# A fused cross-attention and feed-forward block: who reads half of W_proj, eight banks for the last up tiles, and a new order at the end

**Profile.** How to read it: one execution, slowest core, us unless ns; L and a number is a source line. 1 busy time by engine, 2 the same in 40 slices (tenths; PEclk the granted TensorE clock), 3 DMA queues, 4 the chain that set the end, 5 groups by cost and what they waited for, 6 DMA issues and landing times.

```text
span 186.2 us, 3384 instructions
## 1 busy us (share of the span) xinstructions
PE 174.6 (94%) x1239; PEld 131.7 (71%) x1239; DVE 132.0 (71%) x281; ACT 122.2 (66%) x219; POOL 81.0 (44%) x110
## 2 busy tenths in 40 slices
PE   6999889899969999999999999999999999889991
PEld 4786545657748947967789749768789369667991
DVE  1769999962788939655999668748996387735424
ACT  2262669778999878163898875355998641369631
POOL 3519888479560691265262900590718003500000
PEclk9999999999999999999999999999999999999997
DMA  5999000000510000100000001010000000000003
GB/s 169 251 338 314 10 0 5 2 0 2 166 63 0 0 4 0 56 28 32 0 2 4 0 0 58 2 53 5 4 0 0 0 32 28 30 28 4 0 0 113
DMA packets 10026, 8.38 MB, mean 45 GB/s; under 512 B 3181, under 2 KB 9738, under 8 KB 10010
## 3 DMA queue, kind: packets, MB, share of 16 engines
q1 hardware_dynamic: 9554, 8.03, 13.9%
q10 hardware_dynamic: 456, 0.14, 0.3%
HBM read 6.07 MB, written 2.10 MB: 44 GB/s over the span
## 4 chain that ended last, share of the span: by engine, by line
PE 71%; DVE 16%; ACT 5%; issue 2%; DMA 2%; POOL 1%; ACTq 1%; DVEq 0%; POOLq 0%
PE ps L1108 18%; PE ps L1086 8%; PE ps L1090 7%; PE ps L1036 6%; PE ps L1062 5%; PE ps L909 5%; PE ps L1025 4%; PE ps L1045 3%; PE ps L1099 3%; DVE shifted L702 3%; DVE row_max L708 3%; PE ps L1052 3%; PE ps L900 2%; DMA bias_rows<-in_L_ffn_b_fc 2%; PE ps L1076 2%
## 5 line engine op out<-in xcount | busy, mean ns | idle before, releaser
L320 POOL TENSOR_TENSOR shifted<-shifted,row_max 128x512 f32<-128x512 f32 x32 | 32.8, 1045 | 32.5 <-DVE row_max L708 32.5
L1108 PE MATMUL ps<-wprojT,h_hi 128*128 128x288 f32 x128 | 36.2, 307 | 0.0
L1108 PE MATMUL ps<-wprojT,h_lo 128*128 128x288 f32 x128 | 34.6, 295 | 0.0
L748 DVE TENSOR_TENSOR h_lo<-ps,h_hi 128x512 fp32r<-128x512 f32 x32 | 22.1, 691 | 8.6 <-ACT h_hi L519 8.6
L514 ACT ACTIVATE ps<-ps,bias_cols,wscale 128x512 f32<-128x512 f32 x32 | 23.9, 747 | 5.2 <-PE ps L1099 5.2
L1108 PEld LDWEIGHTS ps<-wprojT,h_hi 128*128 128x128 f32 x128 | 24.1, 188 | 0.3
L1108 PEld LDWEIGHTS ps<-wprojT,h_lo 128*128 128x128 f32 x128 | 24.1, 188 | 0.2
L435 ACT ACTIVATE probsT<-ps 128x512 f32<-128x512 f32 x32 | 17.8, 596 | 6.7 <-PE ps L1036 6.5
L1086 PE MATMUL ps<-x2T_hi,wfcT 128*128 128x512 f32 x64 | 21.1, 419 | 0.7 <-DVE h_lo L748 0.6
L702 DVE TENSOR_TENSOR shifted<-ps,mask_neg 128x512 f32<-128x512 f32 x32 | 20.6, 682 | 0.6 <-PE ps L1025 0.5
L708 DVE TENSOR_REDUCE row_max<-shifted 128x8 f32<-128x512 f32 x32 | 20.4, 677 | 0.0
(11 more groups left out here) (142 smaller groups left out, 324.9 us busy)
## 6 DMA issues: line engine op xcount, KB each, us to landing
wfc_sb<-in_L_ffn_W_fc SPq DMA_DIRECT2D x2, 512.0 KB, 7.5
wproj_sb<-in_L_ffn_W_proj SPq DMA_DIRECT2D x1, 1024.0 KB, 8.9
wproj_sb<-in_x SPq DMA_DIRECT2D x2, 512.0 KB, 4.8
out<-x_front SPq DMA_DIRECT2D x8, 128.0 KB, 1.7
out<-wproj_sb SPq DMA_DIRECT2D x8, 128.0 KB, 1.7
x_front<-in_x SPq DMA_DIRECT2D x2, 256.0 KB, 3.7
x_front<-in_x SPq DMA_DIRECT2D x1, 512.0 KB, 7.0
wk_sb<-in_L_xattn_Wk SPq DMA_DIRECT2D x1, 256.0 KB, 4.0
```

Source lines behind the costliest of these rows:

```text
L320: nc.gpsimd.tensor_tensor(scores, scores, row_max[:, u].unsqueeze(2).broadcast_to([P, HH, KC]), ALU.subtract)\
L748: nc.vector.tensor_tensor(h_lo[:, f], bank(key), h_hi[:, f].bitcast(F32), ALU.subtract)\
L1108: last = nc.tensor.matmul(dst[:, 0:DOWN], h[:, f, t * P:(t + 1) * P], wprojT[:, f], start=(f == 0 and n == 0), stop=(f == FC - 1 and n == ...
```

**Old kernel.**

| what | value |
|---|---|
| time, median of three runs | 187.44 us |
| time of the profiled execution | 187.91 us |
| its span in the profile | 186.2 us |
| TensorE matmul busy | 174.6 us, 94% of the span |
| VectorE busy | 132.0 us, 71% |
| ScalarE busy | 122.2 us, 66% |
| share of the chain that ended last | PE 71%, DVE 16%, ACT 5% |
| 48 down matmuls of 288 columns in a row, in the chain from 172.40 us | 6.40 us |
| mean granted TensorE clock | 0.994 |

**Computes.**

```python
x = x + tanh(g_xattn[0]) * xattn(layernorm(x), ctx, ctx, mask, Wq, bq, Wk, bk, Wv, bv, Wo, bo)
x = x + tanh(g_ffn[0])   * ffn(layernorm(x), W_fc, b_fc, A_fc, B_fc, W_proj, b_proj, A_proj, B_proj)

def xattn(q, k, v, mask, ...):                       # 16 heads of 16 columns
    scores = q @ k.T / sqrt(16) + mask * -1e9
    return (softmax(scores) @ v) @ Wo + bo

def fake_quant(w):
    scale = max(abs(w)) / 127
    return clip(round(w / scale), -128, 127) * scale

def qat_lora_linear(x, W, b, A, B):
    return x @ fake_quant(W).T + b + 2.0 * (x @ A.T) @ B.T

def ffn(x, ...):
    h = gelu(qat_lora_linear(x, W_fc, b_fc, A_fc, B_fc))
    return qat_lora_linear(h, W_proj, b_proj, A_proj, B_proj)
```

**Modification.** Four parts. In the first chunk VectorE, behind the first low part and row maximum, reads the second half of transposed W_proj, which ScalarE read behind the fourth up tile. In the last chunk the eight up tiles have eight banks instead of four used twice, and the last four down tiles have the banks of the other chunks. The last down tile's 32 A columns are summed by matmuls of their own into a bank of their own and turned there, ahead of that tile's remaining 256-column matmuls; the four tiles end in the order 0, 1, 3, 2. In the last chunk the transposes 6 and 7 of the shifted scores go ahead of both denominators, and ScalarE takes the first logarithm after the last exponentials.

```diff
--- before.py
+++ after.py
@@ -23,6 +23,7 @@
 DOWN_BANKS = (7, 4, 5, 6)
 INPUT_BANKS = (7, 4)
 UP_BANKS = (7, 4, 5, 6, 7, 4, 5, 6)
+LAST_UP_BANKS = (7, 4, 5, 6, 3, 0, 1, 2)
 
 
 def bank_sequence(chunks):
@@ -50,8 +51,9 @@
             order += [(("xT", c + 1, k), INPUT_BANKS[k]) for k in range(2)] + [(("q", c + 1, m), 2 + m) for m in range(2)]
         if c == 0:
             order += [(("bfcT", 0), 5), (("bfcT", 1), 6)]
-        order += [(("x2T", c, k), k) for k in range(2)] + [(("up", c, f), UP_BANKS[f]) for f in range(2)]
-        order += [(("lora1", c), 5 if c + 1 < chunks else 2)] + [(("up", c, f), UP_BANKS[f]) for f in range(2, 8)]
+        up_banks = UP_BANKS if c + 1 < chunks else LAST_UP_BANKS
+        order += [(("x2T", c, k), k) for k in range(2)] + [(("up", c, f), up_banks[f]) for f in range(2)]
+        order += [(("lora1", c), 5 if c + 1 < chunks else 2)] + [(("up", c, f), up_banks[f]) for f in range(2, 8)]
         if c + 1 < chunks:
             order += scores(c + 1, 0)
             if c == 0:
@@ -59,7 +61,7 @@
             order += scores(c + 1, 1)
             if c == 0:
                 order += [("bprojT", 3)]
-    return order + [(("down", chunks - 1, t), t) for t in range(4)]
+    return order + [(("down", chunks - 1, t), DOWN_BANKS[t]) for t in range(4)] + [("last_t2", 3)]
 
 
 def flamingo_block(nc, x, ctx, mask, g_xattn, g_ffn, Wq, bq, Wk, bk, Wv, bv, Wo, bo,
@@ -159,7 +161,7 @@
         oT = sb("oT", [P, KD, N])
         x2T_hi, x2T_lo = sb("x2T_hi", [P, KD, N], F32R), sb("x2T_lo", [P, KD, N], F32R)
         t1, t2 = sb("t1", [LR, N], F32R), sb("t2", [LR, N], F32R)
-        t2_rows = sb("t2_rows", [P, 2, 4, 2 * R])
+        t2_rows = sb("t2_rows", [P, 3, 4, 2 * R])
         h_hi, h_lo = sb("h_hi", [P, FC, N], F32R), sb("h_lo", [P, FC, N], F32R)
 
         wfc_int = normed[:, 1].rearrange("p t d -> p (t d)").bitcast(BF16).rearrange("p (f d) -> p f d", d=D)
@@ -254,7 +258,7 @@
                 sp.dma_start(x_sb[c], x_chunks[c]).then_inc(x_loaded[c], 16)
 
             for c in range(CHUNKS):
-                for t in range(T):
+                for t in range(T) if c < LAST else (0, 1, 3, 2):
                     wait_read(sp, ("down", c, t))
                     sp.dma_start(out_tiles[c * T + t], x_sb[c][:, t]).then_inc(stored, 16)
             sp.wait_ge(stored, 16 * T * CHUNKS)
@@ -454,6 +458,16 @@
                 nc.scalar.activation(t2[:, t * P:(t + 1) * P], bank(("down", c, t))[0:LR, DOWN:DOWN + P], ACT.Copy)\
                     .then_inc(t2hi_ready, 1)
 
+            def copy_last_t2():
+                act.wait_ge(last_summed, 1)
+                nc.scalar.activation(t2_rows[:, 2], bank("last_t2")[:, 0:2 * R].unsqueeze(1).broadcast_to([P, 4, 2 * R]),
+                                     ACT.Copy, scale=lora_gain[:, 1:2]).then_inc(last_copied, 1)
+
+            def last_t2_high():
+                act.wait_ge(last_turned, 1)
+                nc.scalar.activation(t2[:, (T - 1) * P:], bank("last_t2")[0:LR, P:2 * P], ACT.Copy)\
+                    .then_inc(last_high_ready, 1)
+
             def unround_wfc(n):
                 act.wait_ge(wfc_clipped, n + 1)
                 nc.scalar.activation(wfc_int[:, n * FC // 2:(n + 1) * FC // 2], wfc_halves[n], ACT.Copy, bias=-ROUNDER)\
@@ -476,12 +490,11 @@
                                      bank(key).bitcast(BF16).rearrange("p (k f) -> p k f", k=KD), ACT.Copy)\
                     .then_inc(freed(key), 1)
 
-            def read_wprojT(n):
-                key = ("wprojT", n)
+            def read_first_wprojT():
+                key = ("wprojT", 0)
                 wait_full(act, key)
-                nc.scalar.activation(wprojT[:, n * FC // 2:(n + 1) * FC // 2, 0:D],
-                                     bank(key).bitcast(BF16).rearrange("p (f d) -> p f d", d=D), ACT.Copy)\
-                    .then_inc(freed(key), 1)
+                nc.scalar.activation(wprojT[:, 0:FC // 2, 0:D], bank(key).bitcast(BF16).rearrange("p (f d) -> p f d", d=D),
+                                     ACT.Copy).then_inc(freed(key), 1)
 
             def spread_a():
                 wait_full(act, "aT")
@@ -566,9 +579,12 @@
                 exponentials(c, 4)
                 exponentials(c, 5)
                 t2_high(c - 1, 1)
-                log_denominators(c, 0)
+                if c < LAST:
+                    log_denominators(c, 0)
                 exponentials(c, 6)
                 exponentials(c, 7)
+                if c == LAST:
+                    log_denominators(c, 0)
                 guess_inverse(c, 0)
                 log_denominators(c, 1)
                 guess_inverse(c, 1)
@@ -620,15 +636,18 @@
                 for f in range(FC):
                     gelu(c, f)
                     hidden_high(c, f)
-                    if c == 0 and f in (0, 3):
-                        read_wprojT(f // 3)
+                    if c == 0 and f == 0:
+                        read_first_wprojT()
                 if c < LAST:
                     act.preload_act_table_set(EXP_AND_LN)
             copy_t2(LAST, 0)
-            for t in range(1, T):
-                t2_high(LAST, t - 1)
-                copy_t2(LAST, t)
-            t2_high(LAST, T - 1)
+            t2_high(LAST, 0)
+            copy_t2(LAST, 1)
+            copy_last_t2()
+            copy_t2(LAST, 2)
+            t2_high(LAST, 1)
+            last_t2_high()
+            t2_high(LAST, 2)
 
         @block.vector
         def _(dve):
@@ -742,6 +761,12 @@
                 nc.vector.scalar_tensor_tensor(t1[LOW], bank(key)[LOW], lora_gain[LOW, 0:1], t1[LOW].bitcast(F32),
                                                ALU.mult, ALU.subtract).then_inc(freed(key), 1)
 
+            def read_second_wprojT():
+                key = ("wprojT", 1)
+                wait_full(dve, key)
+                nc.vector.tensor_copy(wprojT[:, FC // 2:, 0:D], bank(key).bitcast(BF16).rearrange("p (f d) -> p f d", d=D))\
+                    .then_inc(freed(key), 1)
+
             def hidden_low(c, f):
                 dve.wait_ge(h_hi_ready, nth(c, FC, f))
                 key = ("up", c, f)
@@ -753,6 +778,12 @@
                 dve.wait_ge(t2hi_ready, nth(c, T, t))
                 nc.vector.tensor_tensor(t2[LOW, tile], bank(("down", c, t))[LOW, DOWN:DOWN + P], t2[LOW, tile].bitcast(F32),
                                         ALU.subtract).then_inc(t2lo_ready, 1)
+
+            def last_t2_low():
+                tile = slice((T - 1) * P, T * P)
+                dve.wait_ge(last_high_ready, 1)
+                nc.vector.tensor_tensor(t2[LOW, tile], bank("last_t2")[LOW, P:2 * P], t2[LOW, tile].bitcast(F32),
+                                        ALU.subtract).then_inc(last_low_ready, 1)
 
             def gated_ffn(c, t):
                 key = ("down", c, t)
@@ -862,6 +893,8 @@
                         row_maxima(c + 1, f)
                     elif c < LAST:
                         mask_scores(c + 1, f)
+                    if c == 0 and f == 0:
+                        read_second_wprojT()
 
             for c in range(CHUNKS):
                 if c == 0:
@@ -872,10 +905,13 @@
                     attention_last(c)
                 feed_forward(c)
             t2_low(LAST, 0)
-            for t in range(1, T):
-                t2_low(LAST, t)
-                gated_ffn(LAST, t - 1)
-            gated_ffn(LAST, T - 1)
+            gated_ffn(LAST, 0)
+            t2_low(LAST, 1)
+            last_t2_low()
+            t2_low(LAST, 2)
+            gated_ffn(LAST, 1)
+            gated_ffn(LAST, 3)
+            gated_ffn(LAST, 2)
 
         @block.tensor
         def _(pe):
@@ -1229,14 +1265,19 @@
                 transpose_shifted(c, 4)
                 transpose_shifted(c, 5)
                 turn_t2(c - 1, 1)
-                denominators(c, 0)
+                if c < LAST:
+                    denominators(c, 0)
                 transpose_shifted(c, 6)
                 transpose_shifted(c, 7)
+                if c == LAST:
+                    denominators(c, 0)
+                    denominators(c, 1)
                 weighted_values(c, 0)
                 if c == 1:
                     wait_read(pe, "bprojT")
                 finish_down(c - 1, 0)
-                denominators(c, 1)
+                if c < LAST:
+                    denominators(c, 1)
                 weighted_values(c, 1)
                 finish_down(c - 1, 1)
 
@@ -1288,17 +1329,56 @@
                     finish_down(c - 1, 3)
                 up(c)
 
-            for t in range(T):
+            def last_down(tiles):
+                key = ("down", LAST, T - 1)
+                for f in tiles:
+                    dst = claim(key) if f == 0 else bank(key)
+                    for h in (h_hi, h_lo):
+                        nc.tensor.matmul(dst[:, 0:D], h[:, f, (T - 1) * P:], wprojT[:, f, 0:D],
+                                         start=(f == 0 and h is h_hi), stop=False, skip_group_check=True)
+
+            def last_t2(half):
```

(51 more changed lines are left out.)

**Effect.** Run time went down by 0.7%.

Thirteen runs of each kernel: 187.44 us before, 186.05 us after, ratio 0.993, 95% interval 0.9907 to 0.9953. The change is faster by 1.39 us. One execution of a later run, 193.07 us at a granted clock of 0.964 where its others had 0.994 or more, was in a slower state and is left out.

A forecast was written before the change was run, and what follows sets the result against it. The prediction took TensorE to bound most of the span, with waits in the three places changed. Gains of 0.6, 0.3 and 0.5 us summed to 1.4 us, so 186.1 us, range 185.4 to 187.2.

The forecast's parts named there:

- VectorE's read: First chunk's up stage: VectorE reads the second half of transposed W_proj behind the first hidden tile; 0.6 us gained.
- the delay of the waiting up tile: First chunk: the up tile waiting on the bank of the second hidden tile's low part comes 0.6 us later.
- the scores coming without their wait of 1.45 us: First chunk: TensorE's 1.45 us idle before the next chunk's scores goes; they start at about 54.1 us instead of 54.9.
- the tight engine: First chunk: VectorE becomes the limit, so its last low part comes only some 0.4 us earlier than 60.17 us.
- the bank that the scores wait for: First chunk: ScalarE's read, ending at 54.7 us, frees this bank late; TensorE idles 1.45 us for it.
- The late transposes ahead of the denominators: Last chunk: second inverse over a microsecond earlier, but VectorE waited only 0.20 us for it; 0.3 us gained.
- The tail: Last chunk's end: eight banks and separate A sums; last of three gated sums starts at 183.0 instead of 183.5; 0.5 us gained.
- the 1.4 us forecast: Tail: eight banks remove the waits of the last four up tiles, about 1.4 us.
- the way to no gain: Tail: weight loads behind 32-column matmuls space at 0.19 us, not 0.11, adding 1.3 us; 187.7 us; no separate chance given.
- the separate sums: Tail: separate A sums cost 16 more weight loads, 1.7 us, less 0.2 us for narrower matmuls.
- the closing waits: Tail: the closing wait goes, as the last tile's 32-column products are turned while its columns are still summed.

**Why the prediction came out, and which of its steps did not.**

The main cause of the 1.39 us is in two places: VectorE instead of ScalarE reading the second half of transposed W_proj in the first chunk (0.95 us of its stretch; alone, on the kernel before, it gave 185.96 us where the kernel before then took 187.07, a ratio of 0.9941), and eight PSUM banks for the last chunk's up tiles (1.20 us of the tail). The other two parts lose: 32-column sums of their own for the last tile, with the order of ends that comes with them, take back 0.66 us, and the new order of the last denominators 0.15 us. So the three parts in the last chunk give 0.39 us together. The forecast was 186.1 us, against 186.05, with a sum of 1.4 us against 1.38 between marks. Two of its terms missed, one by 0.35 us too little and one by 0.45 us too much; that they nearly made up for each other is luck.

- **VectorE's read, forecast 0.6 us, measured 0.95.** Its length (estimate 1.2 us, measured 1.23), the delay of the waiting up tile (0.6) and the scores coming without their wait of 1.45 us were right. What failed is the step that VectorE, as the tight engine, would bring its last low part only 0.4 us earlier: it came 0.95 us earlier. The forecast gives no working for the 0.4 us. From a read that ends at 51.9 us (50.7 and 1.2), twelve operations at the 0.68 to 0.69 us that their rows are long would put the last low part at about 60.1 us, where it was before. But in an unbroken run they start 0.59 to 0.60 us apart (52.14, 52.73, 53.33 us), and 0.61 us already in the trace before (49.09 and 49.70 us), which gives 59.1 to 59.2 us. Measured was 59.22 us with the shift of 0.92 us taken off: VectorE caught up with the 1.23 us that it had been given, and its last low part follows ScalarE's high part again (it starts at 58.30 us, right behind ScalarE's row from 57.67 to 58.27 us). By the Trainium skill, in Perfetto Trace Analysis, Optimizing Scalar/DVE Operations, a profiled length holds a write acknowledgement that overlaps the next instruction. The trace agrees in the overlap, 0.68 us long and 0.59 apart. As to what pays, the forecast named only the bank that the scores wait for. With ScalarE still reading, but two tiles earlier, on a kernel otherwise as before, the scores began earlier still and the next exponential came only 0.37 us sooner; the other 0.57 us came only with the read off ScalarE, as its table load and exponentials follow its last hidden tile.
- **The late transposes ahead of the denominators, forecast 0.3 us faster, measured 0.15 us slower.** That VectorE waited 0.20 us for the second inverse, and that this wait would go, was right; the second inverse started 0.84 us earlier behind GpSimd's subtractions (7.77 us instead of 8.61), not over a microsecond. The step that failed is the silent one, that VectorE's first run of three operations would start no later. It starts with the first inverse, whose sums now stand behind two more transposes on TensorE and whose logarithm now stands behind both remaining exponentials on ScalarE. So the run began 7.29 us behind GpSimd's subtractions instead of 6.84, 0.45 us lost, against 0.29 us won between the two runs (2.14 us instead of 2.43). With the old order put back in the changed kernel the stretch was 10.66 us, as before, instead of 10.82. The times alone are too coarse for this (185.38 us, in intervals that overlap).
- **The tail, forecast 0.5 us, measured 0.54.** TensorE's waits of 0.58 and three times 0.27 to 0.28 us are gone; the first down matmul came 1.18 us earlier behind the chunk's first GELU (6.06 us instead of 7.24), a little under the 1.4 us forecast. The 32-column matmuls started 0.11 us apart, as worked out from transposes, not at the 0.19 us of their weight loads, so the way to no gain that the forecast named didn't happen. The Trainium skill's page TensorE: Matmul & The Clock Gate, section LDWEIGHTS (loading the stationary operand), has a load of 128 columns at 128/1.2 ns, an estimate of 0.107 us; the spacing agrees. What the forecast didn't see is that its own terms, put apart, speak against the separate sums: 1.4 us from the banks and 0.5 us in all leave the sums at a loss of 0.9 us; measured it is 1.20 us, 0.54 and a loss of 0.66. With the sums put back together, and the banks kept, the kernel took 184.97 us, ratio 0.9886, and the stretch from the last chunk's first GELU to the end of the span was 20.01 us instead of 20.67, although the closing waits of 0.51 and 0.60 us returned.

Three of the forecast's sums are slightly off, none by enough to matter: twice 0.89 us is 1.8 us, not 1.7; 187.44 less 1.4 is 186.0 us, not 186.1; and the way to no gain, 187.44 - 0.3 - 0.5 + 1.3, gives 187.9 us, not 187.7.

The terms between marks add up: 0.95 + 1.20 - 0.66 - 0.15 + 0.04 us in the middle chunks, which no run explains, is 1.38 us. The eight banks were measured with the other parts in place and not alone on the kernel before.

**What to carry to other kernels.**

When parts of a change share a stretch, price each alone: work added to a saturated engine to remove a wait at its end has to be smaller than that wait, and here 1.6 us of short matmuls, less some 0.24 us that sixteen others save by 32 columns fewer (0.133 and 0.118 us each), stood against closing waits of 1.1 us. Bringing a second result forward gains nothing if the engine that uses it starts with the first; look at what its run begins with. And when work is moved to an engine with short idle times, count that engine's operations at the distance between their starts, not at the length that a row shows.

**What the runs showed of the hardware that was not expected.**

With 128x128 weights that change each time, matmuls of 288 columns took 0.133 us each (48 in 6.40 us), of 256 columns 0.118 us (eight in 0.94 us), and of 32 columns they started 0.11 us apart: a ninth of the columns takes five sixths of the time. VectorE's operations on 512 columns, 0.67 to 0.69 us long in their rows, started 0.59 to 0.60 us apart in an unbroken run. VectorE took 1.23 us for the read of 1024 bf16 columns out of PSUM that ScalarE does in 1.02 us, both by the lengths of their rows.
